# The first expert stage of a fused macaron block takes the form of the second: rows scattered by expert, outputs scattered to token order

### What is the reference?

```python
def ffn(x, scale, centroids, up_w, down_w):
    xn = rms_norm(x, scale)
    ids = argmin(dist2(xn, centroids), axis=-1)
    out = zeros_like(x)
    for e in range(8):
        h = xn @ up_w[e]                     # 128 -> 512
        a, g = split(h, 2, axis=-1)
        out = where((ids == e)[..., None], (a * silu(g)) @ down_w[e], out)
    return out + x
x = x + 0.5 * ffn(layernorm(x), ...)         # first expert stage
x = x + attention(layernorm(x), ...)         # scan along the 512 tokens
x = x + 0.5 * ffn(layernorm(x), ...)         # second expert stage
```

### What was edited?

The first expert stage is written as the second. Routing statistics come for batches 0 and 1 first, then for the other six; `choose`, `ranks` and `place` work on groups of two batches. ACT writes all normalised rows (before, ACT and GpSimd half each) into `rows_out`, GpSimd scatters them into the slot regions, SyncE loads the slot tiles, ACT makes the residual base of each slot tile, DVE adds it to the output, and GpSimd scatters the sum into `x1_scratch` in token order. When all 39 are stored, SyncE loads `x` back by eight plain transfers of 256 KB, and attention reads it. `route`, both gathers, their buffers and DVE's eight sums are gone. The second stage's code is the same with the stage number as an index.

```diff
-GATHER_BUFS = 7
 DVE_SUMS = 2
...
+ROW_BATCHES = ((0, 2), (2, B))
+ROW_GROUPS = len(ROW_BATCHES)
...
+    x1_dram = nc.dram_tensor("x1_scratch", (TOKENS, D), F32, kind="Internal").ap()
...
-            for b in range(B):
-                xn_written(sp, 0, b)
-                here = slice(BT * b, BT * (b + 1))
-                sp.dma_start(xn_tiles[:, here, :], xn[:, here, :]).then_inc(xn_stored, 16)
             sp.wait_ge(rows_filled, 1)
             sp.dma_start(slot_tiles[:, EMPTY, :], empty_row[:, :]).then_inc(prefilled, 16)
-            for g in range(OUT_GROUPS):
-                sp.wait_ge(y_ready, OUT_GROUP * (g + 1))
-                s = OUT_GROUP * (g % 2)
-                sp.dma_start(y_tiles[:, OUT_GROUP * g:OUT_GROUP * (g + 1), :],
-                             y_out[:, s:s + OUT_GROUP, :]).then_inc(y_stored[g % 2], 16)
...
+            def load_tiles(f):
+                sp.wait_ge(listed, 2 * f + 1)
+                for k in range(SLOT_TILES):
+                    if k == FIRST_LIST:
+                        pad_tiles(f)
+                    load_tile(f, k)
+            load_tiles(0)
+            sp.wait_ge(out_stored[0], 16 * SLOT_TILES)
+            for b in range(B):
+                here = slice(BT * b, BT * (b + 1))
+                sp.dma_start(x[:, here, :], x1_tiles[:, here, :]).then_inc(x1_loaded[b], 16)
+            load_tiles(1)
+            sp.wait_ge(out_stored[1], 16 * SLOT_TILES)
...
+            def fill_tokens():
+                pool.memset(rows_out[:, :, TOKEN + 1:ROW_W], 0.0).then_inc(tokens_filled, 1)
+                pool.iota(rows_out[:, :, TOKEN:TOKEN + 1].bitcast(I32), [[P, TILES]], base=0, channel_multiplier=1).then_inc(tokens_filled, 1)
+            def scatter_rows(f, b):
                 g = [b0 <= b < b1 for b0, b1 in GROUPS2].index(True)
-                pool.wait_ge(pos2_ready, g + 1)
-                xn_written(pool, 1, b)
-                pool.wait_ge(ab_ready, 2 * (b + 1))
+                pool.wait_ge(slots_ready, n_groups * f + g + 1)
+                xn_written(pool, f, b)
+                pool.wait_ge(ab_ready, 2 * (ROW_GROUPS + b + 1 if f else first_row(b)[0] + 1))
                 for t in range(BT * b, BT * (b + 1)):
-                    pool.indirect_dma_start(slot_dram, bass.IndirectOffsetOnAxis(ap=pos2[:, t:t + 1], axis=0),
-                                            rows_out[:, t, :], None).then_inc(scattered[g], 16)
-            def gather_y(t):
-                pool.indirect_dma_start(xn[:, t, :], None, y_dram,
-                                        bass.IndirectOffsetOnAxis(ap=pos_i[:, t:t + 1], axis=0)
-                                        ).then_inc(y_gathered[t // BT], 16)
-            def scatter_out(j):
-                pool.wait_ge(y_ready, SLOT_TILES + j + 1)
+                    pool.indirect_dma_start(slot_dram, bass.IndirectOffsetOnAxis(ap=slots_i[:, f, t:t + 1], axis=0),
+                                            rows_out[:, t, :], None).then_inc(scattered[f][g], 16)
+            def scatter_out(f, j):
+                pool.wait_ge(y_ready, SLOT_TILES * f + j + 1)
                 token = slot_rows2[:, j, TOKEN:TOKEN + 1].bitcast(I32)
-                pool.indirect_dma_start(out_rows, bass.IndirectOffsetOnAxis(ap=token, axis=0),
+                pool.indirect_dma_start(out_rows if f else x1_dram, bass.IndirectOffsetOnAxis(ap=token, axis=0),
                                         out_buf(j), None, bounds_check=TOKENS - 1,
-                                        oob_is_err=False).then_inc(out_stored, 16)
+                                        oob_is_err=False).then_inc(out_stored[f], 16)
...
-            pool.wait_ge(route_ready, 1)
-            pool.wait_ge(xn_stored, 16 * B)
+            fill_tokens()
+            pool.wait_ge(tokens_filled, 2)
+            for b in range(B):
+                scatter_rows(0, b)
             for j in range(SLOT_TILES):
-                if j >= GATHER_BUFS:
-                    pool.wait_ge(xt_transposed, j - GATHER_BUFS + 1)
-                gather_x(j)
-            pool.memset(rows_out[:, :, TOKEN + 1:ROW_W], 0.0).then_inc(tokens_filled, 1)
-            pool.iota(rows_out[:, :, TOKEN:TOKEN + 1].bitcast(I32), [[P, TILES]], base=0, channel_multiplier=1).then_inc(tokens_filled, 1)
-            for s in range(2):
-                pool.wait_ge(y_stored[s], 16 * sum(1 for g in range(OUT_GROUPS) if g % 2 == s))
-            for t in range(Y_AHEAD * BT):
-                gather_y(t)
+                tile_here(pool, 0, j)
+                scatter_out(0, j)
+            pool.wait_ge(out_stored[0], 16 * SLOT_TILES)
+            fill_tokens()
             for i in range(B + 2):
                 if 2 <= i < B + 2:
                     denominator(i - 2)
...
-                if i + Y_AHEAD < B:
-                    for t in range(BT * (i + Y_AHEAD), BT * (i + Y_AHEAD + 1)):
-                        gather_y(t)
...
-            def base(t):
-                b = t // BT
-                xn_written(act, 0, b)
-                last = nc.scalar.activation(x[:, t, :], x[:, t, :], ACT.Identity,
-                                            bias=base_b[:, t:t + 1], scale=base_s[:, t:t + 1])
-                if t % BT == BT - 1:
-                    last.then_inc(base_ready, 1)
...
+            def base_rows(f, j):
+                tile_here(act, f, j)
+                g = min(n_groups - 1, ((j + 1) * D - 1) // (BT * ROW_W) // 2)
+                act.wait_ge(scattered[f][g], 16 * BT * (GROUPS2[g][1] - GROUPS2[g][0]))
                 row = slot_rows2[:, j, :]
                 nc.scalar.activation(out_buf(j), row[:, 0:D], ACT.Identity, bias=row[:, BETA:BETA + 1],
-                                     scale=row[:, ALPHA:ALPHA + 1]).then_inc(base2_ready, 1)
-            def token_parts():
-                act.wait_ge(in_tile_ready, 1)
-                nc.scalar.activation(tok_id[:, SLOT_TILES:2 * SLOT_TILES, :], in_tile[:, :, :], ACT.Copy,
-                                     scale=iota_part[:, :]).then_inc(tok_part_ready, 1)
+                                     scale=row[:, ALPHA:ALPHA + 1]).then_inc(base_ready, 1)
...
-                for i in range(2):
-                    last = nc.scalar.activation(xn[:, BT * b + i, :], x[:, BT * b + i, :], ACT.Identity,
+                for i in range(BT):
+                    last = nc.scalar.activation(rows_out[:, BT * b + i, 0:D], x[:, BT * b + i, :], ACT.Identity,
...
+            transposed_copy(0, 5)
             seed(1, first_rows[1])
+            transposed_copy(0, 6)
             normalise_first(2)
-            transposed_copy(0, 5)
+            transposed_copy(0, 7)
             normalise_first(3)
-            transposed_copy(0, 6)
-            normalise_first(4)
-            normalise_first(5)
-            transposed_copy(0, 7)
-            normalise_first(6)
-            normalise_first(7)
-            columns()
             for c in range(UP_CHUNKS):
                 up_high(c)
+                normalise_first(4 + c)
+            columns()
             act.wait_ge(down_loaded, 16)
             nc.scalar.mul(down_half[:, :], down_raw[:, :, :, :].rearrange("p e c d -> p (e c d)"), 0.5).then_inc(down_ready, 1)
             act.preload_act_table_set("silu_and_others")
-            token_parts()
...
+            def place(f, g):
...
-            def route(f):
...
-                for g in range(X_GROUPS):
-                    v.tensor_tensor(in_slot[:, g, :, :], iota_slot[:, :, :],
-                                    lo[:, X_TILES * g:X_TILES * (g + 1)].unsqueeze(1).to_broadcast([P, P, X_TILES]),
-                                    ALU.is_equal).then_inc(in_slot_ready, 1)
...
-                    if f == 1:
-                        dve.wait_ge(base2_ready, j + 1)
-                        v.tensor_tensor(out_buf(j), y_ps[n % 2][:, 0:D], out_buf(j), ALU.add).then_inc(y_ready, 1)
-                        return
-                    g = j // OUT_GROUP
-                    if j % OUT_GROUP == 0 and g >= 2:
-                        dve.wait_ge(y_stored[g % 2], 16 * (g // 2))
-                    s = OUT_GROUP * (g % 2) + j % OUT_GROUP
-                    v.tensor_copy(y_out[:, s, :], y_ps[n % 2][:, 0:D]).then_inc(y_ready, 1)
+                    dve.wait_ge(base_ready, n + 1)
+                    v.tensor_tensor(out_buf(j), y_ps[n % 2][:, 0:D], out_buf(j), ALU.add).then_inc(y_ready, 1)
...
+                place(f, 3)
+                list_tiles(f, True)
...
+            first_rest(0, done, next_moments)
+            dve.wait_ge(const_made, 10)
+            first_room()
+            while len(ahead) < 2 * BT:
+                next_moments()
+            choose(0, 0, 2)
+            while len(ahead) < 4 * BT:
+                next_moments()
+            place(0, 0)
+            while len(ahead) < BT * (B - 2):
+                next_moments()
+            first_rest(1, ahead[-1], lambda: None)
+            choose(0, 2, 4)
+            place(0, 1)
+            up_low(0)
```

(111 more changed lines are left out.)

333 lines of the change are left out of this document (86 added, 247 removed).

### Where does the old version spend its time?

How to read it: one execution, slowest core, us unless ns; L and a number is a source line. 1 busy time by engine, 2 the same in 40 slices (tenths; PEclk the granted TensorE clock), 3 DMA queues, 4 the chain that set the end, 5 groups by cost and what they waited for, 6 DMA issues and landing times.

```text
span 329.1 us, 5643 instructions
## 1 busy us (share of the span) xinstructions
PE 233.3 (71%) x1266; PEld 183.3 (56%) x1269; DVE 239.7 (73%) x753; ACT 185.6 (56%) x490; POOL 199.6 (61%) x211
## 2 busy tenths in 40 slices
PE   3992269999999356383774928558369799999920
PEld 3992247999999212142443515337345599999920
DVE  4976944666666447999999998999996766666610
ACT  2579107888886217335165364641326688888810
POOL 7440047777640277876876718588876776766660
PEclk9999999999999959877858778585555999999985
DMA  6896001343351121101001000000114444421000
GB/s 184 244 316 193 0 25 49 82 105 99 98 80 51 57 56 50 32 16 32 16 17 32 2 1 9 27 23 14 38 65 126 132 127 123 138 70 50 30 12 0
DMA packets 27879, 23.19 MB, mean 70 GB/s; under 512 B 4538, under 2 KB 24137, under 8 KB 27848
## 3 DMA queue, kind: packets, MB, share of 16 engines
q1 hardware_dynamic: 23304, 13.71, 14.9%
q0 software_dynamic: 4544, 9.12, 10.2%
HBM read 13.04 MB, written 10.23 MB: 71 GB/s over the span
## 4 chain that ended last, share of the span: by engine, by line
DVE 34%; PE 34%; issue 13%; POOL 8%; ACT 3%; DMA 3%; POOLq 1%; ACTq 0%; DVEq 0%
PE y_ps L1330 7%; DVE down_raw L1199 6%; POOL out L496 5%; PE up_ps L1303 4%; PE up_ps L1304 4%; PE up_ps L1305 4%; PE ht_ps L1319 4%; DVE rows_stats L764 3%; POOL x_xn L488 3%; PE tr L1234 2%; DVE up_raw L1150 2%; PE tr L1294 2%; PE up_ps L1248 2%; DVE x_xn L1183 2%; DVE rows_var L783 2%
## 5 line engine op out<-in xcount | busy, mean ns | idle before, releaser
L472 POOL DMA_INDIRECT gathered<-xn_scratch,src_tok x39 | 37.0, 949 | 36.2 <-DVE src_tok L985 22.8
L1003 DVE TENSOR_TENSOR hid<-up_ps,silu 128x256 f32<-128x256 f32 x78 | 33.1, 425 | 33.1 <-ACT silu L618 32.4
L1330 PEld LDWEIGHTS y_ps<-down_half,ht 128*128 128x128 f32 x312 | 46.2, 190 | 7.4 <-issue 1.2
L488 POOL DMA_INDIRECT x_xn<-y_scratch,pos_i x32 | 32.9, 1028 | 25.7 <-DMA y_scratch<-y_out 16.9
L1330 PE MATMUL y_ps<-down_half,ht 128*128 x312 | 47.8, 275 | 0.2
L496 POOL DMA_INDIRECT out<-rows_mem,x_xn x36 | 35.4, 984 | 15.6 <-issue 13.3
L610 ACT ACTIVATE xt_hi<-tr,cols 128x128 fp32r<-128x128 f32 x78 | 28.6, 368 | 20.9 <-PE tr L1294 20.7
L1303 PE MATMUL up_ps<-up_hi,xt_hi 128*128 x78 | 38.2, 489 | 2.6 <-DVE xt_lo L994 2.6
L601 ACT ACTIVATE rows_log<-rows_arg 128x12 f32<-128x12 f32 x12 | 2.5, 212 | 65.8 <-DVE rows_arg L794 65.8
L483 POOL DMA_INDIRECT slot_scratch<-rows_mem,pos x32 | 32.6, 1020 | 10.5 <-issue 8.8
L994 DVE SCALAR_TENSOR_TENSOR xt_lo<-tr,cols,xt_hi 128x128 fp32r<-128x128 f32 x78 | 27.2, 350 | 13.4 <-ACT xt_hi L610 6.2
(11 more groups left out here) (223 smaller groups left out, 604.1 us busy)
## 6 DMA issues: line engine op xcount, KB each, us to landing
x_xn<-slot_scratch SPq DMA_DIRECT2D x39, 72.0 KB, 2.1
y_scratch<-y_out SPq DMA_DIRECT2D x13, 192.0 KB
x_xn<-in_L_attn_inputs SPq DMA_DIRECT2D x8, 256.0 KB, 5.3
up_raw<-in_L_ffn_up_w SPq DMA_DIRECT2D x1, 2048.0 KB, 9.3
xn_scratch<-x_xn SPq DMA_DIRECT2D x8, 256.0 KB, 3.6
slot_scratch<-empty_row SPq DMA_DIRECT2D x9, 72.0 KB, 3.0
gathered<-xn_scratch,src_tok POOLq DMA_INDIRECT x39, 2.8
out<-rows_mem,x_xn POOLq DMA_INDIRECT x36
```

What stands on the lines that cost most here:

```text
L472: pool.indirect_dma_start(gathered[:, j % GATHER_BUFS, :], None, xn_dram, bass.IndirectOffsetOnAxis(ap=src_tok[:, j:j + 1], axis=0)).then_ ...
L488: pool.indirect_dma_start(xn[:, t, :], None, y_dram, bass.IndirectOffsetOnAxis(ap=pos_i[:, t:t + 1], axis=0)).then_inc(y_gathered[t // BT] ...
L1003: v.tensor_tensor(hid[:, n % HID_BUFS, :], up_ps[n % 2][:, 0:HID], silu[:, n % 2, :], ALU.mult).then_inc(hid_ready, 1)
L1330: last = mm(y_ps[n % 2][:, 0:D], ht[:, n % HT_BUFS, c * P:(c + 1) * P], down_half[:, at], start=c == 0, stop=c == 1)
```

### What were the times without the change?

| what | value |
|---|---|
| time, median of 3 (range) | 331.47 us (331.23 to 331.93) |
| the profiled execution: its time, its span | 330.9 us, 329.1 us |
| busy in the span: PE, DVE, ACT, POOL | 71%, 73%, 56%, 61% |
| chain that ended last: DVE, PE, issue, POOL | 34%, 34%, 13%, 8% |
| L472, gathers of rows, x39 | 37.0 us busy, 949 ns each |
| L488, gathers of outputs, x32 | 32.9 us busy, 1028 ns each |
| L483, scatters of rows (second stage), x32 | 32.6 us busy, 1020 ns each |
| L496, scatters of outputs (second stage), x36 | 35.4 us busy, 984 ns each |
| L1128, DVE adds a batch's outputs, x8 | 631 to 744 ns each |
| stretch 60 to 90 us: PE, DVE, ACT, POOL busy, granted clock | 30.00, 19.89, 26.64, 21.85 us, 1.00 |
| stretch 150 to 180 us (attention), the same | 17.55, 29.92, 14.85, 22.12 us, 0.75 |

### What was predicted before the run?

Limits in turn: DVE and GpSimd before the first tiles, TensorE's tiles, then gathers and sums; after the change GpSimd's queue ends the first stage. Savings of 2.9 + 2.9 + 3.3, about 9 us, gave 322.5 us, range 316.5 to 329.5.

### Did it help?

The edit saved 1.7% of the run time.

The changed kernel took 326.2 us (median of 9 runs, 324.25 to 326.79), the kernel before 331.67 us (median of 10 runs beside them): ratio 0.9829, 95% interval 0.9794 to 0.9864. That is 5.5 us less, where 9 were forecast. The profiled execution took 325.04 us with a span of 323.2 us, against 330.9 and 329.1.

The account below looks back on a forecast made before the run.

Parts of the forecast that it names:

- The three terms: Savings at attention's start, before the third batch and from five sums within attention: 2.9 + 2.9 + 3.3, about 9 us.
- Start of attention: End of the first expert stage: attention begins near 116.5 us against 119.4 us, a term of 2.9 us.
- one unbroken GpSimd queue of 71 transfers: First expert stage: 32 row and 39 output scatters, 90.6 us from about 20 us, end the stage at 111 us.
- 2.9 us more before the third batch: Early attention: two waits for gathers (0.7 us each) and two sums (0.74 us each) fall away.
- Five additions in the loop: DVE's full attention stage: five more sums fall away, put at 3 us and entered as 3.3 in the total.
- GpSimd's gathers inside attention's loop: Attention after the third batch: all gathers go, but only sums were counted there, no saving for gathers.
- The second expert stage kept its length: Second expert stage, after attention: it keeps its form, with its length unchanged.

### Why was the prediction right in direction and range, and 3.7 us too low?

The forecast was 322.5 us (316.5 to 329.5) from 331.5 us; measured were 326.2 us, a gain of 5.5 us with a ratio of 0.9829 (0.9794 to 0.9864).

**The main cause of the gain.** About half of it is that DVE no longer adds each batch's outputs to its base: with eight such additions of 128x512 put back into the changed kernel the time rose from 326.2 to 329.1 us, the ratio from 0.9829 (0.9794 to 0.9864) to 0.9926 (0.9893 to 0.9958). The other half came mainly with the way of the outputs: attention gets its input as plain loads of finished rows instead of GpSimd's gathers, so that no batch behind the first waits for one. With the additions in place, going back to stores and gathers raised the time by 2.1 us more, to 331.2 us, ratio 0.9995 (0.9952 to 1.0038). 0.45 us of this is the undoing kernel's own, since GpSimd there does another task between two gathers. That last kernel has the new routing (row scatters by expert, tile list, register-addressed loads) with the old way of outputs and the additions, so the routing alone brought no gain that can be measured. The size of the second part is less sure than that of the first: without the additions, stores and gathers raised the median by 2.6 us but the ratio only to 0.9854 (0.9779 to 0.9929), and some 1.5 us of that kernel's delay was a fall of TensorE's clock.

**The three terms.** Forecast were 2.9 + 2.9 + 3.3 us; the traces of the two kernels show 2.7 + 0.6 + 2.55 us.

**Start of attention: 2.9 us forecast, 2.7 us measured, by another mechanism; that the sizes agree is luck.** The forecast had one unbroken GpSimd queue of 71 transfers, 90.6 us long from 20 us on, end the stage. It started at 16.8 us, its scatters to the slot regions came 1.34 us apart on average instead of 1.26 us, and from 82 us on it kept the pace of the tiles, 1.47 us; only the last few were again at its own pace. TensorE's first expert product came 4.9 us earlier, its last output only 1.95 us earlier. (The first product of the kernel before starts at 49.96 us, not at 50.5 us as the forecast had read.) 0.8 us of the lead were gone at the first output (53.42 us against 57.56 us), where TensorE waited 0.9 us for DVE. Another 2.2 us went when it stalled 1.8 us at 65.8 us for a tile that SyncE could load only behind eight padding stores. With these stores moved behind the next eight loads the last output came 1.55 us earlier, attention's first scan 1.63 us, and the time fell to 323.4 us.

**What the scatters themselves cost.** From the last output to the issue of the plain load pass 6.0 us in the changed kernel (107.86 to 113.86), since three output scatters still start, at 109.0, 110.4 and 111.7 us, and the last must land. In the kernel before with its outputs stored and loaded plainly in slot order it was 2.4 us (110.20 to 112.57). That kernel leaves out the return to token order. It took 326.8 us, as long as the changed kernel within the noise, although it kept the late TensorE start and all eight additions: the return to token order by scatters costs 3.6 us at this place, more than the 2.3 us by which the changed kernel's last output comes earlier.

**The step that failed: 2.9 us more before the third batch; at the first scan 0.6 us are left.** I counted two waits for gathers and two additions that fall away on DVE's row. On that row 2.2 us did come: from the first batch's moments to the third's it takes 7.8 us instead of 10.0 us. But the next step on DVE, the first scan, waits 1.50 us for an exponential on ACT, and ACT works in program order: its logarithm for the second batch stands behind the copy of the first batch's transposed rows (DVE waited 1.54 us for that logarithm, 0.52 us before), its normalising of the second batch and the first exponential behind that. From first moments to first scan this chain takes 10.2 us with all data there; before it took 10.8 us with the waits for gathers in it. When the additions were put back, those of the second and the third batch hid in just these two waits, and the scan came 0.7 us later. It is not the twelve warm-up products of TensorE in the same stretch: without them the scan came at 127.2 us instead of 127.0 us, and the time was 327.3 us.

**Five additions in the loop: 3.3 us forecast, 2.55 us measured.** They are on DVE's full line, as forecast. With the additions, the loop from first scan to last sum took 113.5 to 115.0 us in four kernels; without them, and with the warm-up in place, 111.3 to 112.3 us in three. The difference of the means is 2.5 us, and 1.8 us where they alone were put back, not five times 0.67 us; that the rest of each addition hides in waits of the loop is likely, but no run shows it.

**GpSimd's gathers inside attention's loop cost the kernel before nothing.** With all of them gone and the additions kept, the loop took 114.16 us against 114.28 us. The forecast rightly gave nothing for them. With the new routing the loop was 0.5 us longer with gathers than with plain loads, and 1.5 us longer with the additions in; one trace each, and the cause was not sought.

**The second expert stage kept its length**: 74.35 us from attention's last sum to the last output scatter before, 74.22 us after, as forecast.

### What carries over to other kernels?

An engine's idle gap that ends in the trace with "waits for the gather" is worth only the distance to the next chain that ends there; follow the first instruction behind the gap to all of its waits, on every engine, before adding up gaps and instructions on one row. When a change moves several things, undo them in a square: here the large visible effect, expert products 4.9 us earlier, was worth nothing alone, and a side effect, eight additions gone, was half of the gain. Where one queue issues loads, padding and stores in program order, look at what stands ahead of the transfer that the busiest engine waits for.

### What did the runs show of the hardware?

Three of GpSimd's row scatters took 1.51 to 1.73 us to start instead of 0.97 us; each began 0.3 to 0.6 us after DVE had begun an operation on two SBUF operands of 128x1024, 1.22 us long. Changed kernel, GpSimd and then DVE:

```profile
31.12 1.51 POOL L412 DMA_INDIRECT slot_scratch<-rows_mem,slots_i  x1 [0.30 <-issue]
...
38.80 1.52 POOL L412 DMA_INDIRECT slot_scratch<-rows_mem,slots_i  x1 [0.30 <-issue]
```

```profile
30.57 1.22 DVE L815 TENSOR_TENSOR up_lo<-up_raw,up_hi 128x1024 fp32r<-128x1024 f32 x1
...
38.26 1.22 DVE L815 TENSOR_TENSOR up_lo<-up_raw,up_hi 128x1024 fp32r<-128x1024 f32 x1
```

The Trainium skill, "SBUF — State Buffer", section "Who interferes with whom", says that a DVE instruction with two SBUF inputs contends with a GpSimd instruction that reads SBUF, and that the one that comes second waits for the first to end. The trace agrees where GpSimd came second: 31.12 + 1.51 = 32.6 us, 0.8 us after the DVE operation's end at 31.8 us, where the start takes 0.97 us by itself; the other two also end 0.8 us after DVE's operation. Where DVE came second it shows no such wait: its operation of the same kind at 27.47 us, 0.29 us after a scatter had begun, took 1.23 us.

TensorE's granted clock was 0.53 from 68 to 70 us and 0.61 from 70 to 72 us (mostly the lower level, 1.2 GHz, which would be 0.50) after a stall of 2.0 us with almost nothing on TensorE (0.05 us busy from 66 to 68 us), in the kernel with the changed routing whose outputs go back by stores and gathers. The changed kernel stalled 1.8 us at the same place and kept 1.00. Measured on the first three outputs behind it against the usual 1.47 us each, the stall cost 2.2 us in the changed kernel and 3.8 us in the other, so 0.4 and 1.8 us beyond itself; what made the difference, no run here shows.
